# A transformer block on eight cores: a third place in the ring of exponentials, and a new order of stages

### What does this kernel compute?

```python
sa, ca, ga, sb, cb, gb = mod                       # 256 values each, per sequence
h = layernorm(x) * (1 + ca) + sa
q, k, v = split(h @ w_attn + b_attn, 3)            # 16 heads of 16 channels
att = softmax(causal(q @ k.T / 4))                 # 1024 x 1024 per head
x = x + ga * ((att @ v) @ w_proj + b_proj)
h = layernorm(x) * (1 + cb) + sb
gate, up = fp4(h) @ fp4(w_gate).T, fp4(h) @ fp4(w_up).T     # 704 wide
x = x + gb * (fp4(silu(gate) * up) @ fp4(w_down).T)
```

### What does the change do?

The ring of exponentials gets three places in place of two, and the strings that give each engine's order are new. The memory for the third place comes out of a scratch area of the program, which shrinks from 8192 to 1024 bytes. The numbers of stages of each kind are the same. The strings are cut here to their first lines.

```diff
@@ ORDER @@
     "pe": (
-        "kTkTkkqqVVrmqssqssTovsvsrTvssvqssqssvvrVsvvssVssvsvrsvvsswwwssvvsqrvssqvssvssvswsvssvssTTvssvwwv"
+        "kTTkkkqqVVrqmssqsssTsvrTvssvvoqssqVssvrvssvsvsVssvrvssvvswwsvsswvrssvqssvqssvvwssTwvssvssssTvvvw"
...
     "act": (
-        "nTTqqnVVrvvvvqssqssTssrTbssssybqsqsVrsbyssVsvvsvsrvbsysswswwsnsqrbssyssqssbsssswssTssTwwrybssVss"
+        "nTTqqVrVnvqvvssqsssTsrTbssvsyqsbVssqrssssbyVssvvrssbysswssrwwssbqssyqssnswbsvssssvwsTsTwrsswbsVs"
...
@@ make_plan @@
-    PR_RING = 2
+    PR_RING = 3
...
@@ kernel @@
     nc = bacc.Bacc("TRN2", target_bir_lowering=False, num_devices=CORES,
-                   dynamic_dma_scratch_size=8192)
+                   dynamic_dma_scratch_size=1024)
```

More of the change, by code:

```diff
@@ L65 @@
-        "hddhhd"),
+        "kTTkkkqqVVrqmssqsssTsvrTvssvvoqssqVssvrvssvsvsVssvrvssvvswwsvsswvrssvqssvqssvvwssTwvssvssssTvvvw"
+        "wrsvsVssVqwssvvssqwssvvsswwwssvvrsspssvvpqssvqssvvssvxTssvgssugrssvvvTugssugssvVssvvssuxssvvsshh"
+        "Vvvrvssgqdssuhssvvrsvvsshgpqssdugsvvrssuvvssqssgqpvvvrssuxhssvhgussvrvssvvdgussvvvssrhhgssvvvdss"
+        "vvvssurgssvvvuxssvvvsshhgrssvvvupgussvvvssrdhhssvvvgdussvvgussvvvsshhpxvrvvssgugussvvdhhssvvvssg"
+        "dvrvvssugussvvshpxsvvvsshgugurssvvvdhssvvvsshgvvssuguvvvdxkhhgugupdhhkkgugudhhxdguguhkhgugkukchh"
@@ L66 @@
+        "ddhhkd"),
     "act": (
-        "nTTqqnVVrvvvvqssqssTssrTbssssybqsqsVrsbyssVsvvsvsrvbsysswswwsnsqrbssyssqssbsssswssTssTwwrybssVss"
-        "VqbssqsswwsswsswwsswrnysslssqssxssssqssXlTgssgTrssyxssggassssssssXVvssvharhVyssqssvhgsshvryssssg"
-        "lssrqxssysgsavvqqssgrssXysslhhassrggsysssssrhhvagyssxssssvgrssyXssssrhhagsysssgsslhhrayssgssgxhs"
-        "shssXrasygsgslshhassxgssgyrsssshhassXssrgglyssxsshhassggssyXahhggahghlgxhhXagghhagghahhh"),
+        "nTTqqVrVnvqvvssqsssTsrTbssvsyqsbVssqrssssbyVssvvrssbysswssrwwssbqssyqssnswbsvssssvwsTsTwrsswbsVs"
@@ L71 @@
+        "yVqssbssqwsswsswwssrwssnsylsssxqssqssXlssTssggvrxssTysgsassgssssvXssVssharVhsygvqssssshrssshgyqv"
+        "slsgsxrssssyaqsgqvsrssXhssylvsshgrasysgsssshxhvragssyssssgrssyXsssshhagvryssssgssrlhhsaygsssgxss"
+        "hshsXarsgsygsslahhssssrgxsysgsshsaXshgssrglsysxssahsshsgsgyXahhggahhlggxhhXagghahgghahhh"),
     "dve": (
-        "amiTTaqqMqarrOqcTTWcrWcqWqcrWwwwcrWayycqWqnwcTTyyrwwWcWqqnwwwwwwprtplxFtqyXqQlggurxusTyyTXgguous"
-        "QhohryqndghhrnuyptgdlxqrXusptgqqogruuQshrhlggouxdyushhgoyryrndXguunQshrhoguptgusydrhhlogdyxuXhgu"
@@ L74 @@
-        "ysQrhopgtugusldhhxonXgydngruushhoyprQytgngulxdusXhhoygguusdyQohhnuusdptohhluxuXDdsQdouuseouusofH"
+        "amiTTqqaMrqrqcTTOWcyWqcrqWcrWywcwraWqwcyqWnwwcyTrTwwWcnyqWqwwawwrptwplxFXqtqQlxgrguTusXTggoyuyQu"
+        "srhhognyqrudhnhgptqldxgXruyusqropqygtuQhslhguorgudxrshhoyygXdnuygnrQusrhhoguyptgusdhhlrogydxugXu"
+        "shhQnrpyogtuguslxdhhorXdygungusyhoQpthgnrugulxdsXohhguygusydQohhnuusptohdhluxuXDdsQedouusouusoHf"
         "dddR"),
     "pool": (
-        "nnatssssssssssssssnssssssssssnsssssssssssssssssspsssssssssseellssdxssssssssssssssssssdosxshsssss"
@@ L78 @@
-        "sohssssressssslsrssesssdsoxsshlssssssopsshssssrossdsxsrsshessssssowlhssssssssrohssrdxsssseosshlr"
-        "ossssdssrhxssseoshslsssrssdssosshssxroherolhrohohrrr"),
+        "natnssssssssssssssssssssssssssssnssspsssssssssssssssssssnsesesslssssdsxslssssssssesdssxossshssss"
+        "sssohssssssrslsssrsdsxesossshslssssssosssshssdosrxssssrssspshsssosewsshslssrsosshsssrdxssesosssh"
+        "lssrsssossdsrhxesohslssdssrossshsssxroheolhrrohohrrr"),
     "sp": (
-        "ooLssssosrSsssdrrysysssroyryweesssasrneyellrsssslryyessesrysesreytlsssrryasryssryseeyetnelrryyrr"
@@ L82 @@
-        "teelyyeetrlyeedryeyteltftt"),
+        "ooLssssrssrssSyowersaryssysersensyssoerydsllrslsysresyrssseyesreysstlersyersryrsasyeeytsrlnyerry"
+        "yetlreerytleyedryeyteltftt"),
 }
```

### What does the profiler show before the change?

The page is one execution under the profiler, slowest core; times in us unless marked ns, Lnnn a source line. Parts: engine busy times, 40 slices in busy tenths (PEclk is TensorE's granted clock), DMA queues, the critical chain, the costliest instruction groups (busy, mean ns, idle before and its releaser), DMA issues.

```text
span 367.4 us, 8028 instructions; the slowest of 8 cores (359.5 to 367.4 us)
## 1 busy us (share of the span) xinstructions
PE 342.0 (93%) x2713; PEld 238.3 (65%) x2713; DVE 254.9 (69%) x530; ACT 251.1 (68%) x387; POOL 204.5 (56%) x325
## 2 busy tenths in 40 slices
PE   7999897998999999998988999899999999989993
PEld 7987453425454375676656776687867767888872
DVE  6552886678856566645956873988897897788760
ACT  1354988999798988975758688576686784443310
POOL 8143446323133616694576777687739927772540
PEclk9998999999999999999999999999999999999999
DMA  7958636537228005241543423001102000200001
GB/s 174 278 149 195 130 69 125 135 110 188 47 60 204 11 2 104 45 89 31 127 106 92 88 39 94 8 4 31 42 5 64 19 10 5 64 3 29 2 9 60
DMA packets 27575, 27.97 MB, mean 76 GB/s; under 512 B 8678, under 2 KB 19588, under 8 KB 27524
## 3 DMA queue, kind: packets, MB, share of 16 engines
q1 hardware_dynamic: 27524, 27.36, 30.7%
HBM read 10.30 MB, written 2.11 MB: 34 GB/s over the span
## 4 chain that ended last, share of the span: by engine, by line
PE 60%; DVE 9%; POOL 9%; ACT 9%; issue 8%; DMA 2%; SPq 2%; ACTq 0%; DVEq 0%; POOLq 0%
PE psW L1812 25%; PE psY L1875 12%; PE psS L1855 8%; ACT prob L1313 5%; POOL prob L1130 3%; PE psS L1734 3%; PE psW L1935 3%; PE psW L1887 2%; PE psW L1925 2%; DMA recip_row<-y_recip 1%; SPq L1008 1%; DVE arena L1566 1%; POOL rstd L1156 1%; DVE arena L882 1%; DVE by_blocks L867 1%
## 5 line engine op out<-in xcount | busy, mean ns | idle before, releaser
L1313 ACT ACTIVATE prob<-psS 128x1024 f32<-128x1024 f32 (+2 forms) x160 | 143.5, 945 | 30.1 <-PE psS L1855 18.3
L1130 POOL TENSOR_SCALAR_AFFINE_SELECT prob<-prob 128x128 f32<-128x128 f32 (+1 forms) x176 | 62.6, 386 | 64.2 <-ACT prob L1313 63.8
L1875 PE MATMUL psY<-prob,v_ones 128*17 128x256 f32 (+1 forms) x960 | 78.5, 426 | 7.0 <-POOL prob L1130 6.4
L1812 PE MATMUL psW<-wgu,xqT 128*128 128x352 f32 x384 | 71.2, 331 | 3.5 <-DVE xqT L1598 2.1
L1812 PEld LDWEIGHTS psW<-wgu,xqT 128*128 128x128 f32 x384 | 60.8, 188 | 11.6 <-issue 6.1
L1855 PE MATMUL psS<-qst,kst 64*128 64x256 f32 (+1 forms) x480 | 62.0, 351 | 1.9 <-ACT prob L1313 1.8
L1855 PEld LDWEIGHTS psS<-qst,kst 64*128 64x128 f32 x480 | 35.3, 185 | 39.8 <-issue 19.7
L1875 PEld LDWEIGHTS psY<-prob,v_ones 128*17 128x17 f32 x960 | 19.2, 96 | 36.9 <-POOL prob L1130 14.6
L872 DVE SCALAR_TENSOR_TENSOR arena<-arena,by_blocks 128x704 f32<-128x704 f32 (+1 forms) x30 | 28.2, 941 | 1.0
L1196 POOL TENSOR_TENSOR arena<-arena,h_scales 128x64 f32<-128x64 f32 (+1 forms) x30 | 26.5, 883 | 2.4
L1812 PE MATMUL psW<-hT,wqkv 128*128 128x512 f32 x96 | 27.0, 421 | 0.6 <-DVE hT L1522 0.6
(11 more groups left out here) (152 smaller groups left out, 523.3 us busy)
## 6 DMA issues: line engine op xcount, KB each, us to landing
kst<-parts_k SPq DMA_DIRECT2D x48, 128.0 KB, 2.5
qst<-parts_q SPq DMA_DIRECT2D x48, 128.0 KB, 2.6
x_norm<-x SPq DMA_DIRECT2D x4, 512.0 KB, 4.8
x_res<-x SPq DMA_DIRECT2D x8, 256.0 KB, 2.9
out<-x_res SPq DMA_DIRECT2D x8, 256.0 KB, 2.2
y_all<-y_raw SPq DMA_DIRECT2D x48, 32.0 KB, 2.0
y_all<-w_mod SPq DMA_DIRECT2D x1, 1024.0 KB, 13.6
rows<-mod_dram SPq DMA_DIRECT2D x4, 256.0 KB, 5.0
```

Source lines behind the costliest of these rows:

```text
L1130: ins = nc.gpsimd.affine_select(out=tile, in_=tile, compare_op=ALU.is_ge, fill=0.0, base=0, pattern=[[0, places], [1, P]], channel_multipl ...
L1313: nc.scalar.activation(weights(n, sg, g, kb, r), score_banks(n, sg, g, kb, r), ACT.Exp, scale=D ** -0.5).then_inc(exped, 1)
L1812: last = nc.tensor.matmul(out_ap, *((a, w) if weight_moves else (w, a)), start=(i == 0), stop=(i == len(todo) - 1))
L1875: last = nc.tensor.matmul(psY[j * M:j * M + D + 1, off:off + w], v_ones[:, kb, g * GH + j, :], weights(n, sg, g, kb, r)[:, t, i * w:(i + 1 ...
```

### How fast was the old version?

| what | value |
|---|---|
| time, median of 3 runs | 368.73 us (367.96 to 370.81) |
| span of the profiled execution (slowest core) | 367.4 us |
| spans of the eight cores | 359.5 to 367.4 us |
| TensorE busy | 342.0 us (93%) |
| VectorE busy | 254.9 us (69%) |
| ScalarE busy | 251.1 us (68%), 143.5 us of it exponentials |
| GpSimd busy | 204.5 us (56%), 62.6 us of it masks |

### Did it help?

Run time went down by 1.3%.

The changed kernel takes 363.68 us (median of 6 runs, 362.93 to 364.71) where the one before takes 368.96 us (6 runs on the same chips): a ratio of 0.9867, 95% interval 0.984 to 0.9894. The slowest core's span is 361.7 us in the profiled execution. Seven of the eight cores are shorter, core 5 is not (359.5 us before, 359.7 us after); the medians of the two dies are 358.0 and 357.4 us, before 363.8 and 363.2 us.

A forecast was written before the change was run, and what follows sets the result against it. The prediction took ScalarE and TensorE together as the bound from 40 to 140 us, TensorE alone from 200 to 300 us. Winning about 3 of TensorE's 8.2 us idle gave 368.7 - 3 = 365.7 us, range 360.5 to 370.5 us.

The forecast's parts named there:

- ScalarE's 11.4 us of waits for value products: Before exponentials, mostly behind 140 us where TensorE is the limit: said to be worth nothing by themselves there.
- The waits for scores: ScalarE's 18.3 us of waits, said to be untouched by the ring because scores still have two areas in PSUM.
- TensorE's 8.2 us of idle time: 6.4 us for masks and 1.8 us for exponentials: worth at most themselves, a third to a half won, about 3 us.
- the weight loads' waits: On TensorE, 14.6 us for masks and 19.0 us for exponentials, partly overlapping running products: a little more may be hidden.
- From 200 to 300 us TensorE alone is the limit: In that stretch TensorE's gaps were called next to nothing, save 1.7 us between 220 and 240 us.
- The start to 40 us and the end: Up to 40 us and behind 320 us: no ring wait, and most of TensorE's remaining idle time.
- In the stretch from 40 to 140 us: Bound by ScalarE and TensorE together: exponentials about 18 of every 20 us, TensorE 16.96 to 19.54 of 20.
- The other side: Feed-forward work moved against attention makes late hand-overs, costing TensorE two or three 1.5 us gaps: 372 us; slower, chance 0.15.

### Why was the prediction right on the side, and short on the size?

The main cause of the 5.3 us (368.96 to 363.68 us, ratio 0.9867) is the new order of the stages, which can only run with three places in the ring of exponentials: it starts the scores of more steps ahead of the value products and then does the value products of up to three steps in one run. The third place alone, in the old order, gave a ratio of 0.9953, about 1.7 us. The rest, 0.9%, is the order's. That the order needs the place was shown: with two places it would stop, and with twelve value products moved ahead so that it can run, the kernel takes 407.2 us with two places and 366.5 us with three; ScalarE's waits for value products are 68.1 us against 3.0 us. TensorE's granted clock had no part in the gain: it was 0.98 in the changed kernel and 0.99 before. Which trait of the new order wins how much was shown only in part, as said below.

Point by point:

- *ScalarE's 11.4 us of waits for value products are mostly worth nothing by themselves.* Right. With the third place alone they vanished, 7.1 us of them came back as waits for scores (5.5 us by the medians of the eight cores), and the kernel gained 1.7 us.
- *The waits for scores aren't touched by the ring, as scores still have two areas.* They weren't relieved, and rose from 18.3 to 24.2 us in the changed kernel (17.2 to 21.7 us by the medians): ScalarE meets the next limit.
- *TensorE's 8.2 us of idle time for masks and exponentials are the most that there is to win, a third to a half of it is won, about 3 us.* This is the step that was mis-sized, twice over. The wait for masks didn't fall by half but from 6.4 to 0.3 us. And idle time wasn't the bound: all of TensorE's idle time together fell by 2.0 us, as other waits came up, while its busy time fell by 3.7 us. The forecast allowed for a little more in half a sentence, by the weight loads' waits, and gave it no number. That 3 us came as near to 5.3 us as it did is in part luck: the fall in busy time, which is the larger part, isn't in its sum.
- *From 200 to 300 us TensorE alone is the limit, with nothing between its products.* Its busy share was 20.00 of 20 us in stretches there, and still the last thirty exponentials, which lie there, took 1.9 us less (59.7 to 57.8 us, alike on every core). Of these 1.3 us are given back behind the last exponential, where the new order leaves one gate, one up product and the value products of one step more. The Trainium skill, Perfetto Trace Analysis, in Identifying the Most-Contended Engine, says that the busy share of matmuls is no good measure of how near TensorE is to its peak; this trace agrees.
- *The start to 40 us and the end have no ring wait, and bring nothing.* Right: in the profiled executions the first exponential starts 0.7 us later, and the time behind the last is 1.3 us longer.
- *In the stretch from 40 to 140 us the kernel is bound by ScalarE and TensorE together.* Borne out for most of it: between the exponentials 28 and 84 the changed kernel gains nothing (86.2 to 86.6 us). The 18 of 20 us that the forecast gave to exponentials are all of ScalarE's work there: in the kernel before its exponentials alone take 59.6 us of these 100 us.
- *The other side: the new order costs TensorE late hand-overs, 372 us.* It didn't happen in the changed kernel, but the danger was real. Two small edits at hand-overs of the old order, with the place in, cost 1.7 us between the exponentials 84 and 110 and left no gain that can be measured (ratio 0.9986, 0.9952 to 1.002), and value products put one step earlier throughout gave 475 us.

How much of the gain lies in the value products can be read from the start times. From the first matmul of each of their runs to the first of the next stage, summed over the kernel, TensorE spent 76.4 us before, 75.0 us with the third place alone and 72.5 us in the changed kernel (medians of the eight cores). Of the 3.9 us between the first and the last, 2.0 us are idle time inside these runs (2.7 to 0.7 us). The other 2.0 us (73.6 to 71.6 us) go with 58 runs in place of 77, an estimate of 2.0 / 19 = 0.11 us for each run less; steps of equal shape give 0.13 us for a run of two against two runs of one, and nothing more for a run of three. No run had this price isolated. The new order with twelve value products moved ahead has seven runs more and spends 0.8 us more in them (73.3 us), yet is 1.1% slower than the changed kernel; so the run lengths are a small part of what the moves cost, and where the rest lies is open. Open too is whether some other order for two places would be as good: no search was made, and each of the two that were made for it from the new one was bad (407.2 and 476.5 us). And the scratch area, which shrinks with the third place, was never changed alone.

### What carries over to other kernels?

A place more in a ring is worth little while the consumer's order stays the same: here more than half of the wait went from one buffer to the next (two score areas), for 0.5%. Find anew the order of the engine that is the limit together with it, so that the inputs run further ahead and the consumer works in longer runs; and don't trust either half by itself, since an order made for three places, altered just so far that it runs on two, was 40.7 us worse on two. The idle time of the engine at the limit is no upper bound for such a change: here the larger part came out of its busy time. And the longest pieces in a chain of waits aren't the price of mending them: two were taken up, one left the chain, and nothing was won.

### What did the runs show of the hardware that was not expected?

TensorE pays for changing from value products to another kind of product even when nothing is late. Value products start a median of 7 ns apart within a run, four of them going side by side for the most part, but the first matmul of the next stage starts a median of 310 ns after the last value product, in all of the kernels alike (309 or 310 ns). There were 77 such changes per core before, 28.1 us in all, and 58 after, 20.5 us. Part of each is work that has to be done anyhow; what two runs of one step cost over one run of two is the 0.13 us above. The weight loads of the next stage start with its matmuls and not ahead of them, as the loads of TensorE in the kernel before show (start, us, instruction, idle before):

```profile
236.49 0.56 PEld L1875 LDWEIGHTS psY<-prob,v_ones 128*17 128x17 f32 x16 [0.33 <-issue]
237.48 0.54 PEld L1855 LDWEIGHTS psS<-qst,kst 64*128 64x128 f32 x8 [0.42 <-issue]
```

The Trainium skill, TensorE: Matmul & The Clock Gate, in The mechanism (of packing small matmuls), says that weights for one tile of the array load during running matmuls only where these use other groups of rows. This trace doesn't agree inside a run of value products, which use all rows: their sixteen loads are over at 236.49 + 0.56 = 237.05 us, while their matmuls count as running up to 236.49 + 1.06 = 237.55 us. So that rule by itself doesn't explain why the next stage's loads come no earlier; the reason is open.
